# Moving the input-weight load and the output-weight load in the issue order of a pipelined gated delta rule

**Profile.** The page is one execution under the profiler, slowest core; times in us unless marked ns, Lnnn a source line. Parts: engine busy times, 40 slices in busy tenths (PEclk is TensorE's granted clock), DMA queues, the critical chain, the costliest instruction groups (busy, mean ns, idle before and its releaser), DMA issues. The chain is left out here.

```text
span 1558.7 us, 31096 instructions
## 1 busy us (share of the span) xinstructions
PE 1450.6 (93%) x10256; PEld 1053.1 (68%) x10256; DVE 1098.7 (70%) x2693; ACT 800.4 (51%) x2367; POOL 751.5 (48%) x1035
## 2 busy tenths in 40 slices
PE   3689999999999999999999999987998999988996
PEld 2358777777787777877877778775554545555675
DVE  5579889789898897898988988964544444445345
ACT  1547667758666677576766775743110233331121
POOL 0536675675666756757667567545001012223232
PEclk8889999999999999999999999999999777698999
DMA  1221130112211302122113021110211900001413
GB/s 44 75 67 28 48 74 22 54 41 55 54 28 48 74 22 54 33 62 54 29 47 74 22 54 33 28 20 1 88 31 42 363 1 1 1 1 38 143 52 115
DMA packets 128653, 82.67 MB, mean 53 GB/s; under 512 B 92304, under 2 KB 110992, under 8 KB 128368
## 3 DMA queue, kind: packets, MB, share of 16 engines
q1 hardware_dynamic: 125152, 73.46, 17.2%
q0 software_dynamic: 2256, 6.18, 1.1%
q10 hardware_dynamic: 1088, 1.05, 0.2%
HBM read 62.90 MB, written 17.74 MB: 52 GB/s over the span
## 5 line engine op out<-in xcount | busy, mean ns | idle before, releaser
L903 DVE SCALAR_TENSOR_TENSOR dr_acc<-dr_pp,dr_wh,dr_acc 128x509 f32<-128x509 f32 (+2 forms) x384 | 277.8, 744 | 67.2 <-ACT dr_acc L763 61.3
L1122 PE MATMUL dr_pp<-xnT,dr_wh 128*128 128x512 f32 x512 | 241.2, 605 | 10.7 <-DMA dr_wh<-in_w_head 5.4
L718 POOL TENSOR_TENSOR dr_ds<-dr_dl,dr_hs 128x512 f32<-128x512 f32 x48 | 50.6, 1054 | 228.4 <-ACT dr_dl L866 228.4
L1122 PEld LDWEIGHTS dr_pp<-xnT,dr_wh 128*128 128x128 f32 x512 | 93.8, 193 | 94.3 <-issue 76.1
L763 ACT ACTIVATE dr_acc<-dr_pp,dr_wh 128x512 f32<-128x512 f32 x128 | 86.4, 691 | 105.7 <-PE dr_pp L1122 101.7
L1277 PE MATMUL dr_pp<-dr_wo,xn 128*128 128x256 f32 x512 | 121.3, 380 | 4.1 <-issue 4.1
L1154 PE MATMUL dr_pp<-dr_wh,xnT 128*128 128x256 f32 x512 | 121.6, 387 | 0.0
L1277 PEld LDWEIGHTS dr_pp<-dr_wo,xn 128*128 128x128 f32 x512 | 93.4, 190 | 21.3 <-issue 11.4
L1154 PEld LDWEIGHTS dr_pp<-dr_wh,xnT 128*128 128x128 f32 x512 | 97.5, 195 | 13.6 <-issue 1.0
L1947 POOL TENSOR_SCALAR_AFFINE_SELECT at_pT<-at_pT 128x128 f32<-128x128 f32 x128 | 36.1, 292 | 143.3 <-ACT at_pT L2094 142.3
L730 POOL TENSOR_TENSOR xn<-xn,dr_zs 128x512 f32<-128x512 f32 x64 | 81.6, 1274 | 44.6 <-DVE xn L1097 44.6
(11 more groups left out here) (291 smaller groups left out, 3621.8 us busy)
## 6 DMA issues: line engine op xcount, KB each, us to landing
dr_rows<-gt_rows SPq DMA_DIRECT2D x64, 256.0 KB, 3.8
dr_wh<-in_w_head SPq DMA_DIRECT2D x16, 776.0 KB, 5.9
ex_w<-in_moe SPq DMA_DIRECT2D x18, 608.0 KB, 13.1
dr_wo<-in_w_out SPq DMA_DIRECT2D x16, 256.0 KB, 2.8
dr_sorted_x<-ex_zero SPq DMA_DIRECT2D x1, 3999.0 KB, 29.9
so_xt<-dr_sorted_x SPq DMA_DIRECT2D x3, 1032.0 KB, 10.2
m_w<-in_moe SPq DMA_DIRECT2D x8, 384.0 KB, 3.0
dr_blocks_l<-dr_nl SPq DMA_DIRECT2D x128, 16.0 KB, 1.7
```

The lines of the kernel that those rows point to most:

```text
L903: ins = dve.scalar_tensor_tensor(acc[q][:, back:], flat(ps)[:, 0:S - back], wh[at.ps][:, col:col + 1], acc[q][:, back:], ALU.mult, ALU.add)
L1122: mm = pe.matmul(flat(ps), wh[at.ps][:, w0:w0 + P], k.xnT[:, kt, b * S:(b + 1) * S], start=(kt == 0), stop=(kt == KT - 1))
```

**Old kernel.**

- median of 3 runs: 1560.41 us (1560.27 to 1560.53)
- the profiled execution, its time and its span: 1560.53 us, 1558.7 us
- mean granted TensorE clock over the span: 0.952
- busy share of the span: PE, DVE, ACT, POOL: 93%, 70%, 51%, 48%
- issues of dr_wh<-in_w_head on the SyncE queue: 539.60, 601.42, 663.76, 726.09 us
- PE in the slices of the head loop, tenths of busy time: 9 in nearly all

**Reference program.**

```python
mixed = silu(causal_conv1d(x @ w_qkv, conv_w))       # 4 taps
q, k, v = split(mixed)                               # q, k: l2 norm per head
beta = sigmoid(x @ w_b); g = -exp(A_log) * softplus(x @ w_a + dt_bias)
def step(St, inp):
    St = St * exp(g_t)
    v_old = einsum('bhk,bhkv->bhv', k_t, St)
    delta = (v_t - v_old) * b_t
    St = St + k_t[..., None] * delta[:, :, None, :]
    return St, einsum('bhk,bhkv->bhv', q_t, St)
core = rms_norm(core) * norm_weight * silu(x @ w_z)
x = x + core @ w_out
```

**Patch.** Two names move in ORDER, and one of them loses a `+`; nothing else of the program differs.

- `loadwo+++` (the wo of the following head) stands behind `y0++` and so ahead of `scatx++`, where it stood just behind it.
- `loadw++` becomes `loadw+` and moves from behind `row3+` to behind `silu7+`, in the window before. It loads head h+2 into the slot of head h, and waits until TensorE has done the last product of head h among conv, vals and gate. That is `vals2+`, nearly at the end of the same window. In the SyncE queue `putx+`, `puty+`, and the next window's `scaty++`, `loadwo+++`, `scatx++` and `row2+` now follow it.

```diff
-conv_r3+ tapc0+ queries0+ silu0+ tapa3+ v0++ tapb3+ yz+ conv_r2+ v1++ tapa2+ dexp0+ y0++ project_r3+++ m0++
-qsq0+ conv5+ gap3+ tapc3+ v2++ dexp1+ tapb2+ keys1+ silu3+ tapc2+ ds0++ y2++ a0++ conv_r5+ xa0++ keys0+ scatx++ loadwo+++ m2++
+conv_r3+ tapc0+ queries0+ silu0+ tapa3+ v0++ tapb3+ yz+ conv_r2+ v1++ tapa2+ dexp0+ y0++ loadwo+++ project_r3+++ m0++
+qsq0+ conv5+ gap3+ tapc3+ v2++ dexp1+ tapb2+ keys1+ silu3+ tapc2+ ds0++ y2++ a0++ conv_r5+ xa0++ keys0+ scatx++ m2++
...
-loadw++ o0++ m3++ corev0++ output0++ tapc4+ dl0++ mt1+ gram1+ rhs1++ ksq1+ recall1++ am3++ mt2+ gram2+ conv_r4+ nl0+ v5++
+o0++ m3++ corev0++ output0++ tapc4+ dl0++ mt1+ gram1+ rhs1++ ksq1+ recall1++ am3++ mt2+ gram2+ conv_r4+ nl0+ v5++
...
-silu7+ vals1+ lane6+ silu6+ lane7+ gate0+ corev3++ rhs3++ core_r1++ solve3++ lane8+ qs3++ project1++
+silu7+ loadw+ vals1+ lane6+ silu6+ lane7+ gate0+ corev3++ rhs3++ core_r1++ solve3++ lane8+ qs3++ project1++
 project_r0++ gap0 output3++ gate_r0+ lane9+ lane10+ putx+ core2++ dl3++ vals_r1+ gate1+ yl+ am0+ lane11+ gate2+
 lane12+ square3++ vals3+ o3++ core_r2++ am1+ project_r1++ project2++ gate_r1+ vals_r3+ puty+ vals2+ scal gate_r2+
```

**Effect.** Run time went up by 2.7%.

The changed kernel took 1603.96 us (1596.02 to 1608.38) beside 1560.34 us (1559.52 to 1560.53) of the kernel before: a ratio of 1.027, with a 95% interval of 1.024 to 1.030. It is slower by 43.6 us.

The account below looks back on a forecast made before the run. The prediction took TensorE to bound the head loop. The later delay, X's 3.6 us a window, counted in 14 windows, made 50 us of loss and a forecast of 1611 us, between 1580 and 1645 us.

Parts of the forecast that it names:

- TensorE sets the pace, and a stall in it lengthens the window: Head loop: TensorE works nearly without a gap in windows of 62.3 us, so any stall in its order lengthens the window.
- The transfers are off the path with 4.6 us (Y) and 6.5 us (X) to spare: Head loop before the change: scatters land at 663.5, v0 reads Y at 668.10, y0 reads X at 670.05.
- The stores go behind the load and land at 6.1 us after the end of vals2: SyncE queue: putx and puty stand behind the 776 KB and land at about 664.8 instead of 655.2; vals2 ends at 658.70.
- The sum: The later of the two delays counts, 3.6 us a window, over 14 windows for heads 2 to 15: 50 us.
- Y late by 2.8 us, X by 3.6 us, 14 times, 50 us: Head loop: Y complete at 670.9 and X at 673.7 delay v0 and y0; the later counts in 14 windows.
- A clock that falls with the stalls: TensorE's clock might fall with its stalls; given only as a reason for the upper side, 1645 us, with no separate size.
- the upper side of the range: Up to 1645 us, for windows in which all transfers are slower together, or a clock that falls with the stalls.
- The move of the output-weight load costs 0.45 us and some landing time: SyncE queue: loadwo takes 0.45 us ahead of scatx, which lands some 2.5 us later behind the 256 KB.
- The rows for the third and fourth chunk come later but cost nothing: Later rows move gap2 and gap3 by some 11 us, but their exponentials run only at 685, so nothing is counted.
- The strongest way to no loss, stores that pass the load: Small stores pass the weight load and land at 662; stall under 1 us a window, about 1568 or 1560 us.
- Nothing is gained by the earlier weights: Head loop: loading the weights earlier gains nothing, since conv1 of that head comes some 60 us later.

**Why the direction and the mechanism were right, and the size a little too large.**

The main cause is shown: the changed kernel is 43.6 us (2.7%) slower because the two stores of the inverted blocks to DRAM (putx and puty) stand behind both the wait for vals2, the group of TensorE's products at the end of the window that the load waits for, and the 776 KB of new weights in the SyncE queue. So the scatters into the tiles Y and X, which read those stores back, end after TensorE wants them (Y for the products v0, X for y0). In the profiled executions, 40.4 us apart, TensorE waited 22.4 us for Y and 11.6 us for X in 14 windows, where it had waited for neither. With the wait left in place and the transfer taken back the kernel took 1561.28 us, with the transfer ahead of the stores but without the wait 1561.69 us, with the wait and half of the transfer 1583.32 us, and with wait and load behind the stores 1558.97 us, against about 1560 us before. Neither is the cause alone; their sum exceeds the spare time.

- *TensorE sets the pace, and a stall in it lengthens the window.* Right: 34.0 us of new waits, and a span 40.4 us longer. POOL, DVE and ACT were busy for the same time as before within 2 us each.
- *The transfers are off the path with 4.6 us (Y) and 6.5 us (X) to spare.* That they are off it was right, and so were the 6.5 us; the 4.6 us were misread. They count from the landing of the last part of X (663.5 us) to the start of v0 (668.10 us). v0 waits only for Y, whose last part was issued by 659.65 us and landed some 2 us later: Y too had 6.5 us. Issuing the stores some 6 us later, with nothing ahead of them, agrees: it moved the time by 0.12% (interval -0.06% to +0.30%), with waits of 1.0 us in all and none for Y. The sum does not use the 4.6 us.
- *The stores go behind the load and land at 6.1 us after the end of vals2.* Right in kind, a little long: in a window followed through, where vals2 ended at 686.99 us, the first scatter into Y began 5.5 us after it, at 692.49 us. The stores took 4.6 to 4.7 us from issue to landing instead of 1.7; with half of the load ahead it was 3.3 us.
- *Y late by 2.8 us, X by 3.6 us, 14 times, 50 us.* This is the term that was sized too large. Measured from the end of vals2, v0 began 1.3 us and y0 2.1 us later than before in that window, and 1.7 and 2.9 us later in the mean of the 14. That y0's delay alone counts was right: 14 x 2.9 us is the whole loss of the profiled execution (the median loss is 43.6 / 14 = 3.1 us a window). Besides the landing of the stores, the steps behind it were taken too long in that window: from the first issue of the scatter into Y to the start of v0 it took 5.2 us (6.1 predicted), and from the end of those issues to the start of y0 4.2 us (4.8 predicted).
- *A clock that falls with the stalls* stood only in the upper side of the range, not in the sum. It did happen, in 3 of 14 windows, and cost 4.3 us in v0. The sum has no term for it, so it came by luck that it made up part of what the waits had been overestimated by: without it the miss would have been larger.
- *The move of the output-weight load costs 0.45 us and some landing time.* By itself nothing (1558.81 against 1559.54 us). On top of the other move it cost about what the sum gave it (0.45 us of issuing and some 0.6 us of landing a window, about 15 us in 14 windows). Measured, it was nearly 17 us between the medians and 11.1 us between the profiled executions: with the input-weight load moved alone, the kernel took 1587.31 us instead of 1603.96 us, the waits for X were 3.3 us instead of 11.6 us, and the loss was 1.7% instead of 2.7%. It puts a 0.45 us issue and 256 KB ahead of the last scatter, at a moment when nothing is to spare.
- *The rows for the third and fourth chunk come later but cost nothing.* Right in effect, and by 8 us instead of the 11 predicted: GpSimd's third difference began 15.8 us after the start of vals2 instead of 7.75, and the exponentials that read it ran at 29.0 us after it, later than before by 2.1 us only, which is the delay of y0 in that window.
- *The strongest way to no loss, stores that pass the load.* It did not happen: with 776 KB ahead the stores' medians were 4.6 to 4.8 us from issue to landing, with nothing ahead 1.7 to 1.8 us.
- *Nothing is gained by the earlier weights.* Right: TensorE had not waited for them in the loop before, and does not after.

Windows of the changed kernel last from 64.1 to 66.3 us, where nearly all were 62.3 us before. Two things differ from window to window. The eight issues into Y took 5.0 to 5.1 us in three windows and 3.8 to 3.9 us in the others, and the wait for Y is 2.4 to 2.7 us in those three. The landing of X varies: the wait for it was 0.4 us in one window and 2.4 us in another, behind the same issues. Both were there before as well, inside the spare time (issues into Y of 3.8 to 5.2 us, landings of X of 1.8 to 2.9 us, and of 1.8 to 3.8 us after the change). Why one burst of issues takes longer, or one X lands 2 us later than another, the runs do not show, and it stays open.

**What to carry to other kernels.**

A queue that issues transfers in order is a schedule of its own: before a load moves in it, ask what stands behind it, and add the time that it waits to the time that its bytes take, since both hold back the small stores behind. Take the spare time of those small transfers from the trace, all the way to the reader's start; a delay under it costs nothing, and the first microsecond beyond it costs a microsecond in every window. An early prefetch belongs behind the latency-critical stores, and here two places further in the queue, behind the two stores instead of ahead of them, were the whole difference between 2.7% slower and no change.

**What the runs showed of the hardware that I had not expected.**

- A 128 KB store on the SyncE queue landed 1.8, 3.3 and 4.6 us after its issue with 0, 388 and 776 KB issued directly ahead of it: about 1.4 us for each 388 KB, while the load itself landed in 4.7 to 4.8 us. By these medians the store lands some 0.4 to 0.8 us behind the load ahead of it. A 16 KB part of Y landed 3.4 us after its issue instead of 1.9 us when the 776 KB stood directly ahead of the scatter.
- TensorE's granted clock fell after single idle times of 2.4 to 2.6 us in a loop in which it was busy for over 62 us of each window of 64 to 66 us: v0 took 3.4 to 3.7 us at a clock of about 0.55 (mostly its lower level, 1.2 GHz) instead of 2.08 us. It fell around waits of 2.37 us (with another of 1.01 us shortly before), 2.57 and 2.44 us, but not behind one of 2.68 us, nor behind a wait for X of 2.39 us, so the length of the last wait alone does not decide it. The Trainium skill, page "TensorE: Matmul & The Clock Gate", section "Part 1: The HAM clock gate (the 'warmup' mystery)", says that a monitor sets the clock by how busy the engine has been recently; that in these 14 windows the slow v0 all stood directly behind waits agrees with it.
- Eight issues of 16 KB each on the SyncE queue took 3.75 to 3.8 us in most windows, about 0.47 us for each, and 5.0 to 5.1 us in three of the 14. This alone made the wait behind them about 1.2 us longer.
